# Second attention: POOL's two gathers of a step placed between the two pairs of differences

## The edit

In POOL's loop of the second attention, `fetch(b + 6)` moves from ahead of `low_halves(b, 0)` to behind `bias(b + 3)`, and so directly ahead of `low_halves(b, 1)`. No instruction, wait or buffer is added or removed. It acts in steps 1 to 25; the gathers of batches 0 to 6 ahead of the loop stay where they are.

```diff
                         if b % QH == 0 and 0 <= b // QH - 2 < NQD - 1:
                             score(b // QH - 2)
-                        if inside(b + 6):
-                            fetch(b + 6)
                         if inside(b):
                             low_halves(b, 0)
                         if inside(b + 3):
                             bias(b + 3)
+                        if inside(b + 6):
+                            fetch(b + 6)
                         if inside(b):
                             low_halves(b, 1)
```

## The computation

```python
# end of the second layer: the two experts' rows of each token, weighted and added
out = jnp.zeros_like(xf).at[st].add(eo_flat[slot] * w)
...
def _L1_xattn_ref(x, cond, w_q, w_k, w_v, w_out, b_out):
    q = (x @ w_q).reshape(B, SQ, N_HEADS, D_HEAD)
    k = (cond @ w_k).reshape(B, SKV, N_HEADS, D_HEAD)
    v = (cond @ w_v).reshape(B, SKV, N_HEADS, D_HEAD)
    attn = jnp.einsum('bqhd,bkhd->bhqk', q, k) * scale
    attn = jax.nn.softmax(attn, axis=-1)
    out = jnp.einsum('bhqk,bkhd->bqhd', attn, v).reshape(B, SQ, N_HEADS * D_HEAD)
    return out @ w_out + b_out
...
x = x + _L0_ffn_ref(_layernorm(x, axis=-1), ...)
x = x + _L1_xattn_ref(_layernorm(x, axis=-1), ctx_768, ...)
```

## Baseline

| what | value |
|---|---|
| time, median of 3 runs | 928.63 us (928.31 to 932.64) |
| the profiled execution's own time | 929.45 us |
| its span, first to last instruction | 927.6 us |
| mean granted TensorE clock | 0.970 |
| busy, share of the span | PE 93%, DVE 66%, ACT 60%, POOL 53% |
| POOL's differences, L635 | 128 of 1165 ns, 146.6 us busy |
| POOL's gathers, L624 | 64 of 1014 ns, 64.9 us busy |

### Its profile

One profiled execution on the slowest core, in us unless ns is written; L12 is line 12 of the kernel. 1 busy time (PEld: TensorE's weight loads), 2 busy tenths in 40 slices (PEclk: granted clock), 3 DMA queues, 4 the chain that ended last, 5 costly groups with the idle time before them and its releaser, 6 DMA issues.

```text
span 927.6 us, 27674 instructions
## 1 busy us (share of the span) xinstructions
PE 860.0 (93%) x10651; PEld 717.2 (77%) x10651; DVE 608.8 (66%) x1615; ACT 556.9 (60%) x1131; POOL 495.4 (53%) x600
## 2 busy tenths in 40 slices
PE   7999998886999879999999999999999998896994
PEld 3565555552899769889889888898898887896994
DVE  4678888861122367768779788788787765544662
ACT  3787777540666546666666666666666664345772
POOL 6455887666000276556556556565563443563674
PEclk8999999988899979999999999999999999998998
DMA  7750110011444244531000000000000000124450
GB/s 212 214 176 19 34 37 28 23 36 61 124 137 132 67 143 128 179 138 63 17 10 18 16 11 18 14 13 17 12 16 6 5 4 2 62 94 120 124 136 14
DMA packets 61698, 62.19 MB, mean 67 GB/s; under 512 B 8673, under 2 KB 53544, under 8 KB 60802
## 3 DMA queue, kind: packets, MB, share of 16 engines
q1 hardware_dynamic: 53634, 45.47, 16.3%
q0 software_dynamic: 7136, 14.71, 5.0%
q10 hardware_dynamic: 800, 0.24, 0.1%
HBM read 32.99 MB, written 28.39 MB: 66 GB/s over the span
## 4 chain that ended last, share of the span: by engine, by line
PE 72%; DVE 10%; issue 8%; POOL 5%; DMA 2%; ACT 1%; SPq 0%; POOLq 0%; DVEq 0%; ACTq 0%
PE sf L914 9%; PE sf L927 7%; PE of L963 7%; PE sf L906 6%; PE jf L898 6%; PE sf L1141 4%; PE sf L1151 4%; DVE cmx L1469 4%; PE jf L914 4%; PE sf L1183 2%; PE sf L765 2%; PE of L804 2%; PE sf L902 2%; POOL out L713 2%; POOL buf L707 2%
## 5 line engine op out<-in xcount | busy, mean ns | idle before, releaser
L635 POOL TENSOR_TENSOR pl<-pT,ph 128x512 bf16<-128x512 f32 x128 | 146.6, 1165 | 86.5 <-DVE ph L1610 86.4
L624 POOL DMA_INDIRECT gb<-eo,slots x64 | 64.9, 1014 | 105.5 <-DMA eo<-rows 90.0
L1469 DVE TENSOR_REDUCE cmx<-mf 128x8 bf16<-128x1024 f32 x64 | 78.3, 1223 | 29.9 <-PE mf L791 29.3
L1309 ACT ACTIVATE pT<-sf 128x1024 f32<-128x1024 f32 x64 | 65.6, 1025 | 49.6 <-PE sf L933 49.6
L927 PEld LDWEIGHTS sf<-qTs,kTs 64*128 64x128 f32 x1024 | 62.9, 189 | 24.7 <-issue 23.0
L1616 DVE TENSOR_REDUCE cmxb<-mf 128x8 bf16<-128x1024 f32 x64 | 78.2, 1222 | 5.3 <-PE mf L950 5.3
L586 POOL DMA_INDIRECT buf<-gu,slots x64 | 63.9, 998 | 27.9 <-issue 13.7
L927 PE MATMUL sf<-qTs,kTs 64*128 64x128 f32 x1024 | 75.2, 287 | 0.0
L914 PE MATMUL sf<-ctxT,wk 96*128 96x128 f32 x504 | 71.6, 286 | 1.7 <-issue 1.7
L1872 DVE TENSOR_TENSOR rows<-sf,dn 128x256 f32<-128x256 f32 x40 | 17.0, 425 | 83.0 <-PE sf L1151 83.0
L1246 ACT ACTIVATE pTf<-sf 128x1024 f32<-128x1024 f32 x64 | 62.6, 1021 | 12.8 <-PE sf L773 12.8
(11 more groups left out here) (270 smaller groups left out, 2632.1 us busy)
## 6 DMA issues: line engine op xcount, KB each, us to landing
buf<-zero SPq DMA_DIRECT2D x12, 516.0 KB, 8.8
rows<-buf SPq DMA_DIRECT2D x47, 129.0 KB, 2.2
buf<-zero SPq DMA_DIRECT2D x20, 256.0 KB, 4.0
rows<-buf SPq DMA_DIRECT2D x40, 128.0 KB, 2.2
eo<-rows SPq DMA_DIRECT2D x40, 128.0 KB, 2.1
gu<-in_gu SPq DMA_DIRECT2D x4, 1024.0 KB, 5.9
rows<-in_x SPq DMA_DIRECT2D x8, 256.0 KB, 4.6
gu<-in_w SPq DMA_DIRECT2D x2, 1024.0 KB, 6.3
```

The lines of the kernel that those rows point to most:

```text
L624: nc.gpsimd.indirect_dma_start(out=gb[t % 4 * 2 + k][:, :], out_offset=None, in_=eo0[:, :], in_offset=bass.IndirectOffsetOnAxis(ap=slots0[ ...
L635: nc.gpsimd.tensor_tensor(pl[h][:, :, c, :], pT[h][:, :, c, :], ph[h][:, :, c, :], ALU.subtract)\
L1309: nc.scalar.activation(pT[h][:, :, :, :].rearrange("p r c n -> p r (c n)"), S1, ACT.Exp, scale=D1 ** -0.5)\
L1469: nc.vector.reduce_max(to, mf[:, :, :].rearrange("p c (j k) -> p c j k", j=QH), AX.X)\
```

## A guess before measuring

The prediction took TensorE to set the pace in the second attention, busy 50.00 of 50.00 us. Its sum on the path was 25 x 0 us, giving 928.6 us, range 926.5 to 931.5 us, with 90% within 0.5%.

## On the chip

The kernel needs nearly the same time, 0.3% more.

| | kernel before | changed kernel |
|---|---|---|
| median of 42 runs each | 931.32 us (925.26 to 935.58) | 933.94 us (929.11 to 939.86) |
| ratio, 95% interval | 1 | 1.003 (1.0017 to 1.0043) |
| profiled execution | 929.45 us | 933.67 us |
| mean granted TensorE clock | 0.970 | 0.965 |

The change makes the kernel slower by 0.3%, 2.6 us between the medians. That is within half a per cent and clear of the noise. The medians of this table come from 42 runs of each kernel; the 928.63 us of before came from three of them.

A forecast was written before the change was run, and what follows sets the result against it.

The forecast's parts named there:

- 25 x 0 us: Sum on TensorE's path in the second attention: the moved gathers cost or save nothing in each of 25 steps.
- almost 6 us of room: TensorE first reads what the second pair wrote at 616.57; the first difference, done near 610.7, is enough.
- The way to a slower end that the prediction named: Shifted pair stretches the evacuation before TensorE's next weighing by 0.35 us in each of 25 steps: 937 us; slower 6%.
- The first pair of differences did not start earlier: POOL's first pair waited for DVE anyway, 1.40 us idle after the gathers, so their old place becomes more waiting.
- about 1.3 was foretold: POOL's second pair starts about 1.3 us after its 608.24 and ends near 611.8 instead of 610.55.
- the gathers come later: Gathers come about 6.5 us later, against two steps of 14 us before DVE uses them.

## Review

### Why the prediction was wrong

**The main cause.** The gathers, placed ahead of POOL's second pair of differences, made that pair start 1.33 us later in its step. In the five steps in which DVE chooses experts, the pair then met L1681, an operation of the choice on 128x64 elements with two tensor inputs in SBUF: it took 2.55 us instead of 0.22. Behind it in DVE's list stood the evacuation, which empties the PSUM bank that TensorE's next weighing (the matmuls of values with exponentials) writes. TensorE sat idle for 0.33 to 0.35 us until the bank was free and lost the 0.16 us by which this weighing otherwise overlaps the matmuls before it. Each such step took 14.56 us instead of 14.07. With the gathers at the new place in these steps alone, the last 26 steps of the attention took 368.56 us, exactly as with the whole change (366.04 us before), and the kernel 1.0031 of before (1.0011 to 1.0051); with them at the old place in these steps alone it was 366.10 us and 1.0001 (0.9977 to 1.0025).

**The prediction gave 928.6 us and "no change on the path", 25 x 0 us.** The step that failed is this sum, which put the cost on TensorE's path at nothing in every step. It followed the readers of what the late pair writes, TensorE above all, and found almost 6 us of room. That part was right: with the gathers at the old place in the five steps with the choice and at the new place in the other 20, nothing was lost (366.10 us for the last 26 steps of the attention, 366.04 before). But the sum had no term for what runs on DVE beside the pair, and in 5 of the 25 steps that cost 0.49 us, 2.5 us together. The trace of before had the answer: in a choice step L1678 and L1679 took 0.94 and 1.08 us beside the second pair, while L1681, an operation of the same size behind the pair, took 0.22. So the trace showed that POOL stretches the choice, and that the evacuation behind it ended at 611.92, 0.43 us before TensorE's weighing started at 612.35. Of these 0.43 us only 0.27 were room, as a weighing that waits starts 0.16 us after the evacuation's end (615.56 and 615.72). The three operations took 0.94 + 1.08 + 0.22 = 2.24 us before and 0.26 + 0.22 + 2.55 = 3.03 us with the change. That is 0.79 us more, and 0.79 - 0.27 = 0.52 us, near the 0.49 us measured for the step.

**The way to a slower end that the prediction named came close to the mechanism, but had the wrong operation and the wrong size.** The prediction said that the shifted pair could stretch the evacuation, hold TensorE by that for 0.35 us in each of 25 steps and end at 937 us; 6% went to slower ends beyond half a per cent. That the gap came out at 0.35 us is luck: the figure was not worked out from the room or from the hold. The evacuation was never stretched itself (L1601 took 0.42 or 0.43 us in every run); it stood behind a held operation, and this happens in 5 steps of 25: 5 x 0.49 = 2.5 us. The time stayed within 0.5% of before, as was thought likeliest, but outside the range.

**The range was also placed on too few runs.** It was centred on 928.63 us, the median of three runs. In 42 runs the same kernel has a median of 931.32 us and lies between 925.26 and 935.58. About half of the distance between the forecast 928.6 and the measured 933.94 us is this, and half the change. A better centre would not have mended the sum, though: against 931.32 us, a cost of nothing still misses the 2.6 us between the medians.

**What was right.** The first pair of differences did not start earlier, since it waits for DVE: its idle time grew from 1.40 to 3.82 us. The second pair started 1.33 us later in its step, where about 1.3 was foretold. That the gathers come later costs nothing: with them behind both pairs the kernel took 930.18 us, 0.9994 of before (0.9968 to 1.0019).

**Being held is not enough; what stands behind the held operation decides.** In the steps after a choice, DVE's L1688 (two inputs in SBUF, 128x64) was held in the changed kernel even longer than L1681. Groups of DVE from 400 to 740 us, kernel before and then the changed one (count, busy us, mean ns):

```profile
L1688 DVE TENSOR_TENSOR wk<-rkq,oh 128x64 f32<-128x64 f32 x5 | 2.6, 525 | 0.0
...
L1681 DVE TENSOR_TENSOR oh<-rev,bestq 128x64 f32<-128x64 f32 x6 | 1.3, 224 | 0.2
```

```profile
L1688 DVE TENSOR_TENSOR wk<-rkq,oh 128x64 f32<-128x64 f32 x5 | 14.7, 2937 | 0.0
L1681 DVE TENSOR_TENSOR oh<-rev,bestq 128x64 f32<-128x64 f32 x6 | 12.9, 2154 | 0.2
```

L1688 went from 525 to 2937 ns and its step stayed at 14.20 us, and in DVE's list the evacuation for the next weighing stands ahead of it there. The run with the evacuation moved ahead of the choice tests this on the choice step: L1678 was held for 2.70 us, and the step took 14.20 us instead of 14.56.

**What the hold is.** The traces show which operations are held beside a pair of differences: those of DVE that read two tensors from SBUF (L1678, L1679, L1681, L1688) and L1651, a tensor_scalar with one such tensor (1.20 us, and 0.34 to 0.43 in the first steps, where no pair ran beside it). The reduction L1677, started beside the pair in the kernel before, took 0.21 us, and L1601, which reads PSUM, 0.42 or 0.43 as always. The Trainium skill, "SBUF — State Buffer", section "Who interferes with whom", says that a DVE instruction with two SBUF inputs contends with a GpSimd instruction that reads SBUF, since its second input comes through the shared read interface, and that a reduction never contends. The traces agree, with 2.55 against 0.22 us for L1681 and 0.21 us for the reduction L1677 beside the pair. That the hold is one of these ports was not tested by a run of its own; what the runs test is that it comes and goes with the overlap of the two operations. The same section of the Trainium skill says that the order of issue decides which of the two blocks. Here L1681 is recorded as started 0.18 us ahead of the pair (612.24 and 612.42) and was the one that waited; the recorded starts may not be those of the ports, but by the trace an earlier start did not protect it. Another operation that started as early was not held: L1669, a tensor_scalar with one tensor in SBUF, started 0.17 us ahead of the second pair in the kernel before (608.07 and 608.24) and took 0.34 us, as it does without a pair.

### What to carry to other kernels

Before moving an operation of POOL, look at which instructions of DVE will run beside it in every kind of step, the rare ones too, and at what stands behind them in DVE's list. A small operation with two SBUF inputs took the time of both differences that POOL had ready (2.55 us instead of 0.22); where a PSUM evacuation was next in order, TensorE paid. Put the evacuation first (14.20 us for the step instead of 14.56), or leave POOL's long operations at their old times: with the gathers behind both pairs, the step took 14.07 us as before. Compare a stage by the lengths of its steps, which agree within 0.03 us here, where the kernel's time scatters by 10 us.

### What the runs showed of the hardware

An operation of DVE with two inputs in SBUF that is already under way by the record when POOL starts two differences (`pl = pT - ph`) back to back is held through both: L1681 took 2.53 to 2.55 us in all ten such steps of two kernels (the whole change, and the gathers moved in these steps alone), L1678 2.70 to 2.71 us in the five of the kernel with the evacuation ahead of the choice, for two differences of 2.28 us together. One that starts while the first difference runs got through at its end: L1678, started 0.34 us into the pair in the kernel before, took 0.94 us (608.58 to 609.52), and L1679 behind it 1.08 us beside the second difference. Why the first kind does not get in between the two was not settled. POOL's gathers did not hold these operations: L1678 and L1679 took 0.26 and 0.22 us beside one.
